# Pairwise field products on one core: rows walked in reverse, the second block's fields loaded in the first block's last row, the last output tile finished in two parts

### What does this kernel compute?

```python
row_idx, col_idx = np.triu_indices(16, k=1)
p = emb_inputs[:, row_idx]          # (2048, 120, 256), fp32
q = emb_inputs[:, col_idx]
out = jnp.einsum('bpe,pef->bpf', p, weight) * q + bias
```

### Which lines change?

Rows go from field 14 down to field 0, and the units of a row from j = 15 down, so a block's rows now have 1, 2, ... 15 units. Fields of block 0 are loaded one for each row, two rows ahead. Field j of block 1 is loaded in block 0's last row, behind the stores of the unit that used it last. The split of block 1's first row is done at block 0's last unit. The last output tile is multiplied, biased and stored in two halves.

```diff
+def row_field(row):
+    return ROWS - 1 - row % ROWS
...
+    for row in range(BLOCKS * ROWS):
+        i = row_field(row)
+        for j in range(FIELDS - 1, i, -1):
+            units.append(Unit(len(units), row // ROWS, i, j, row))
...
+LAST_USE = {u.j: u.n for u in UNITS if u.blk == 0}
+SPLIT_AT = {(LAST_OF_ROW if row == ROWS else FIRST_OF_ROW)[row - 1]: row for row in range(1, BLOCKS * ROWS)}
...
+def pieces(o):
+    if o < OUTS - 1:
+        return [(o, slice(0, COLS))]
+    return [(o + t, slice(BANK * t, BANK * (t + 1))) for t in range(TILES)]
...
             def load_field(blk, f):
...
+                if blk == 1 and f > 0:
+                    sp.wait_ge(multiplied, CHUNKS * (LAST_USE[f] + 1))
+                if blk == 1 and f == 0:
+                    sp.wait_ge(x_lo_ready, TILES * ROWS)
                 sp.dma_start(fields[:, f], x_cols[:, f, :, block_cols(blk)]).then_inc(field_landed[f], 16)
...
             load_weights(0)
             for t in range(TILES):
-                sp.dma_start(fields[:, 0, :, tile(t)], x_cols[:, 0, :, tile(t)]).then_inc(first_landed[t], 16)
-            load_field(0, 1)
+                sp.dma_start(fields[:, ROWS - 1, :, tile(t)], x_cols[:, ROWS - 1, :, tile(t)]
+                             ).then_inc(first_landed[t], 16)
+            load_weights(1)
+            load_field(0, ROWS)
+            load_field(0, ROWS - 2)
             sp.dma_start(biases[:], bt).then_inc(bias_landed, 16)
-            load_weights(1)
-            load_field(0, 2)
             load_weights(2)
-            load_field(0, 3)
             for u in UNITS:
                 n = u.n
+                if u.blk == 0 and u.first and u.i >= 2:
+                    load_field(0, u.i - 2)
                 if n + WBUFS < len(UNITS):
                     load_weights(n + WBUFS)
-                if u.blk == 0 and u.i == 0 and u.j + 3 < FIELDS:
-                    load_field(0, u.j + 3)
-
-                if u.blk == 0 and u.first and u.i >= 1:
-                    load_field(1, u.i - 1)
-                if u.blk == 1 and n == len(UNITS) // BLOCKS:
-                    load_field(1, ROWS - 1)
-                    load_field(1, ROWS)
                 store(n)
+                if u.blk == 0 and u.i == 0:
+                    load_field(1, u.j)
+                if u.blk == 0 and u.i == 0 and u.j == 1:
+                    load_field(1, 0)
...
-                if u.first and u.row + 1 < BLOCKS * ROWS:
-                    split_row(u.row + 1)
+                if u.n in SPLIT_AT:
+                    split_row(SPLIT_AT[u.n])
...
+                    for piece, cols in pieces(o):
+                        dve.wait_ge(matmul_done, piece + 1)
+                        nc.vector.tensor_tensor(staged[:, o % STAGES, cols], sums[:, o % SLOTS, cols],
+                                                fields[:, u.j, m, cols], ALU.mult).then_inc(multiplied, 1)
```

More of the change, by code:

```diff
@@ L28, with __init__ @@
 class Unit:
-    def __init__(self, n, blk, pair, i, j, row):
-        self.n, self.blk, self.pair, self.i, self.j, self.row = n, blk, pair, i, j, row
-        self.first = j == i + 1
+    def __init__(self, n, blk, i, j, row):
+        self.n, self.blk, self.i, self.j, self.row = n, blk, i, j, row
+        self.pair = i * (2 * FIELDS - 1 - i) // 2 + j - i - 1
+        self.first = j == FIELDS - 1
+def row_field(row):
+    return ROWS - 1 - row % ROWS
 def all_units():
     units = []
[L38 to L43, removed]
+    for row in range(BLOCKS * ROWS):
+        i = row_field(row)
+        for j in range(FIELDS - 1, i, -1):
+            units.append(Unit(len(units), row // ROWS, i, j, row))
     return units
@@ L110, in load_field @@
+                if blk == 1 and f == 0:
+                    sp.wait_ge(x_lo_ready, TILES * ROWS)
                 sp.dma_start(fields[:, f], x_cols[:, f, :, block_cols(blk)]).then_inc(field_landed[f], 16)
             def store(n):
+                u = UNITS[n]
                 for m in range(CHUNKS):
                     o = CHUNKS * n + m
[L115 to L118, removed]
+                    for piece, cols in pieces(o):
+                        sp.wait_ge(biased, piece + 1)
+                        sp.dma_start(out_cols[:, u.pair, m, block_cols(u.blk)][:, cols], staged[:, o % STAGES, cols]
+                                     ).then_inc(stored[o % STAGES], 16)
@@ L141, in _ @@
                 store(n)
+                if u.blk == 0 and u.i == 0:
+                    load_field(1, u.j)
+                if u.blk == 0 and u.i == 0 and u.j == 1:
+                    load_field(1, 0)
             for s in range(STAGES):
-                sp.wait_ge(stored[s], 16 * len(range(s, OUTS, STAGES)))
+                stores = sum(len(pieces(o)) for o in range(s, OUTS, STAGES))
+                sp.wait_ge(stored[s], 16 * stores)
         @block.tensor
@@ L164, in _ @@
                                                stop=(c == CHUNKS - 1 and w == LO))
-                    mm.then_inc(matmul_done, 1)
+                        if t == TILES - 1 or len(pieces(o)) > 1:
+                            mm.then_inc(matmul_done, 1)
         @block.scalar
@@ L175, in split_row @@
             def split_row(row):
-                blk, i = divmod(row, ROWS)
+                blk, i = row // ROWS, row_field(row)
                 if row >= 2:
@@ L179, in split_row @@
                 if row > 0:
-                    act.wait_ge(field_landed[i], 16 * blk + (16 if i > 0 else 0))
+                    act.wait_ge(field_landed[i], 16 * (blk + 1) if i < ROWS - 1 else 16)
                 for t in range(TILES):
@@ L198, in _ @@
                     column = CHUNKS * u.pair + m
-                    act.wait_ge(multiplied, o + 1)
-                    nc.scalar.activation(staged[:, o % STAGES], staged[:, o % STAGES], ACTF.Identity,
-                                         bias=biases[:, column:column + 1]).then_inc(biased, 1)
+                    for piece, cols in pieces(o):
+                        act.wait_ge(multiplied, piece + 1)
+                        nc.scalar.activation(staged[:, o % STAGES, cols], staged[:, o % STAGES, cols], ACTF.Identity,
+                                             bias=biases[:, column:column + 1]).then_inc(biased, 1)
         @block.vector
@@ L211, in split_row @@
             def split_row(row):
-                i = row % ROWS
+                i = row_field(row)
                 for t in range(TILES):
@@ L224, in _ @@
                     split_weights(u.n + 2)
-                if u.first and u.row + 1 < BLOCKS * ROWS:
-                    split_row(u.row + 1)
-                dve.wait_ge(field_landed[u.j], 16 * (u.blk + 1))
+                if u.n in SPLIT_AT:
+                    split_row(SPLIT_AT[u.n])
+                dve.wait_ge(field_landed[u.j], 16 * (u.blk + 1) if u.j != ROWS - 1 else 16 * u.blk)
                 for m in range(CHUNKS):
                     o = CHUNKS * u.n + m
-                    dve.wait_ge(matmul_done, o + 1)
                     if o >= STAGES:
                         dve.wait_ge(stored[o % STAGES], 16 * (o // STAGES))
-                    nc.vector.tensor_tensor(staged[:, o % STAGES], sums[:, o % SLOTS], fields[:, u.j, m],
-                                            ALU.mult).then_inc(multiplied, 1)
+                    for piece, cols in pieces(o):
+                        dve.wait_ge(matmul_done, piece + 1)
+                        nc.vector.tensor_tensor(staged[:, o % STAGES, cols], sums[:, o % SLOTS, cols],
+                                                fields[:, u.j, m, cols], ALU.mult).then_inc(multiplied, 1)
 def kernel(r_emb_inputs, L0_rec_weight, L0_rec_bias):
```

### Where does the old version spend its time?

The page is one execution under the profiler, slowest core; times in us unless marked ns, Lnnn a source line. Parts: engine busy times, 40 slices in busy tenths (PEclk is TensorE's granted clock), DMA queues, the critical chain, the costliest instruction groups (busy, mean ns, idle before and its releaser), DMA issues.

```text
span 1335.3 us, 14923 instructions
## 1 busy us (share of the span) xinstructions
PE 1311.9 (98%) x5760; PEld 1082.4 (81%) x5760; DVE 792.8 (59%) x780; ACT 735.1 (55%) x781; POOL 0.2 (0%) x4
## 2 busy tenths in 40 slices
PE   7899999999999999999999999999999999999998
PEld 6677888888888888888878888888888888888886
DVE  4446565656565665666656655656565665666666
ACT  4445555555555555555655555555555555555565
POOL 0000000000000000000000000000000000000000
PEclk9999999999999999999999999999999999999999
DMA  8997777777676777778887676666666666666665
GB/s 309 369 352 280 259 267 251 261 253 265 247 272 242 277 266 260 262 271 290 294 309 276 226 267 241 241 237 245 243 240 246 241 234 245 239 243 237 245 246 216
DMA packets 112870, 349.25 MB, mean 262 GB/s; under 512 B 12064, under 2 KB 12192, under 8 KB 112800
## 3 DMA queue, kind: packets, MB, share of 16 engines
q1 hardware_dynamic: 112800, 348.30, 73.3%
HBM read 96.59 MB, written 251.66 MB: 261 GB/s over the span
## 4 chain that ended last, share of the span: by engine, by line
PE 90%; DMA 4%; ACT 2%; DVE 2%; issue 1%; SPq 0%; DVEq 0%; ACTq 0%
PE sums L160 90%; DMA w_raw<-wt 4%; ACT staged L200 2%; DVE staged L233 1%; ACT w_split L173 1%; DVE x_split L215 1%; ACT x_split L184 0%; SPq L117 0%; SPq L110 0%; SPq L99 0%; SPq L122 0%; DVE w_split L207 0%; SPq L124 0%; DVEq L232 0%; ACTq L180 0%
## 5 line engine op out<-in xcount | busy, mean ns | idle before, releaser
L160 PE MATMUL sums<-x_split,w_split 128*128 128x512 f32 x5760 | 1311.9, 390 | 17.9 <-DVE x_split L215 9.6
L160 PEld LDWEIGHTS sums<-x_split,w_split 128*128 128x128 f32 x5760 | 1082.4, 188 | 246.9 <-issue 22.1
L200 ACT ACTIVATE staged<-staged,biases 128x1024 f32<-128x1024 f32 x480 | 550.8, 1153 | 558.0 <-DVE staged L233 557.8
L233 DVE TENSOR_TENSOR staged<-sums,fields 128x1024 f32<-128x1024 f32 x480 | 575.4, 1219 | 77.3 <-PE sums L160 75.7
L207 DVE TENSOR_TENSOR w_split<-w_raw,w_split 128x512 fp32r<-128x512 f32 x240 | 166.1, 692 | 450.7 <-ACT w_split L173 450.7
L173 ACT CAST w_split<-w_raw 128x512 fp32r<-128x512 f32 x240 | 145.6, 607 | 35.8 <-DMA w_raw<-wt 35.6
L215 DVE TENSOR_TENSOR x_split<-fields,x_split 128x1024 fp32r<-128x1024 f32 x60 | 70.9, 1222 | 10.2 <-ACT x_split L184 10.2
L184 ACT CAST x_split<-fields 128x1024 fp32r<-128x1024 f32 x60 | 59.9, 1046 | 2.6 <-DMA fields<-xt 2.6
L173 ACT ACT_TABLE_LOAD x1 | 1.3, 1283 | 0.7 <-PEq L250 0.7
L250 POOL MEMSET const-bfloat16-1.0<- 128x1 bf16 x1 | 0.1, 101 | 0.0
L250 POOL MEMSET const-uint8-127<- 128x1 uint8 x1 | 0.1, 101 | 0.0
## 6 DMA issues: line engine op xcount, KB each, us to landing
out<-staged SPq DMA_DIRECT2D x480, 512.0 KB, 2.9
w_raw<-wt SPq DMA_DIRECT2D x240, 256.0 KB, 3.8
fields<-xt SPq DMA_DIRECT2D x31, 1024.0 KB, 8.2
fields<-xt SPq DMA_DIRECT2D x2, 512.0 KB, 5.3
biases<-bt SPq DMA_DIRECT2D x1, 120.0 KB, 8.0
```

The costliest lines, as they stand in the source:

```text
L160: mm = pe.matmul(sums[:, o % SLOTS, tile(t)], w_split[:, u.n % WBUFS, w, c, P * m:P * (m + 1)], x_split[:, u.row % 2, x, c, tile(t)], star ...
L200: nc.scalar.activation(staged[:, o % STAGES], staged[:, o % STAGES], ACTF.Identity, bias=biases[:, column:column + 1]).then_inc(biased, 1)
L233: nc.vector.tensor_tensor(staged[:, o % STAGES], sums[:, o % SLOTS], fields[:, u.j, m], ALU.mult).then_inc(multiplied, 1)
```

### What were the times without the change?

| | before |
|---|---|
| time, median of 3 (range) | 1335.62 us (1334.8 to 1336.47) |
| the profiled execution: time, span | 1337.07 us, 1335.3 us |
| TensorE matmul busy | 1311.9 us (98%), 5760 matmuls |
| VectorE, ScalarE busy | 792.8 us (59%), 735.1 us (55%) |
| DMA | 348.3 MB on the queue, 262 GB/s mean |
| TensorE's idle time by what ended it | 9.6 us the splitting of x (two waits, longest 8.3 us), 7.5 us the multiply out of PSUM (7 waits) |

### What did the forecast say?

The prediction took TensorE to bound the kernel. Its terms, -9 us start, +12 last row, +1 border and -1.2 tail, summed to about +3 us, so 1338.5 us, range 1330 to 1346 us.

### What happened to the run time?

Run time went up by 1.4%.

The changed kernel takes 1355.7 us (1355.02 to 1357.7) against 1336.05 us: a ratio of 1.0144, 95% interval 1.0132 to 1.0155, so it is 19.6 us slower. The prediction was 1338.5 us, with a range from 1330 to 1346 us.

What follows compares the result with a forecast made beforehand.

Steps and rivals of the forecast that it cites:

- TensorE bounds the kernel; the rest lies at the edges: Whole kernel: TensorE, at 0.2265 us a matmul, takes 1305 us for 240 units; the other 31 us lie at the edges.
- The start would lose 13 us instead of 21.9: Kernel's start: short rows need fewer new fields, but the second row's early split makes TensorE wait about 4 us; 13 us lost.
- The last row would lose 12 us by bytes over bandwidth, 360 to 380 GB/s: Block 0's last row: 2.36 MB a unit takes 6.2 to 6.5 us against 5.44; 12 us lost after prefetched weights.
- The border would cost about 1 us more: Start of block 1: rows of one and two units run while the queue drains, costing about 1 us more.
- The tail would gain 1.2 us: After the last matmul: halving the multiply and bias, 1.23 and 1.15 us, saves 1.2 us.
- The other side, about 1331 us, if the three buffers carried the row: Block 0's last row: late loads have slack, three weight buffers lose only 5 us; about 1331 us; chance of faster 0.25.

### Why was the prediction wrong?

**Main cause.** The kernel became 19.6 us slower because the weights of block 0's last row queue behind a unit's stores and the second block's fields, and land too late for three buffers. They took 8.3 us to land. The loop in which landed weights are split, a unit two places earlier is multiplied, biased and stored, and only then the next weights are issued took some 14 us for two units that cost TensorE 10.9. With five raw weight buffers, so that weights are asked for two units earlier, and the row's transfers otherwise the same, the kernel took 1329.1 us, 26.6 us less than the change and 0.56% less than the kernel before. Measured against 0.2265 us a matmul, the last row and the border to block 1 lost 29 us in the change and about 2 us with five buffers.

**TensorE bounds the kernel; the rest lies at the edges.** Right: 0.2265 us a matmul held outside the start, the last row with its border, and the tail.

**The start would lose 13 us instead of 21.9.** Nearly right: 14.7 us.

**The last row would lose 12 us by bytes over bandwidth, 360 to 380 GB/s.** The size, 14.4 us, was near by luck; the reason was wrong. None of the rows that it was worked out from shows 360 to 380 GB/s. The row moved only 337 GB/s, and that rate was a result, not a limit: with the weights ahead of the field the same transfers moved 376 GB/s, and with five buffers 414 GB/s. With four fields at every second unit, the 14 us loop appeared at 251 to 288 GB/s. The prediction did say that weights queue directly behind the stores and the field, but gave this no price. The price could have been read from the kernel before: its chain of waits from 41 to 93 us goes round the same loop, at 13.05 us for two units, in the stretch where the prediction saw only the load of bytes on the queue.

The Trainium skill, HBM Reference, section "Specifications (TRN2)", gives about 358 GB/s as a core's share and about 425 GB/s for a core streaming alone. The 414 GB/s measured here comes near the second and goes past the first.

**The border would cost about 1 us more.** This step failed, and it makes 12 of the 17 us by which the forecast missed: the border between the blocks cost 14.6 us instead of 1.3. The prediction priced a queue that drains; what it left out is that late weights stop the split of the next row. In the programs of ScalarE and VectorE that split stands behind the split of the weights two units ahead. With rows of one and two units behind the border, it is needed at once, so late weights which TensorE could have waited for stop it now: 8.4 us, then a stretch at half clock and another stop of 2.0 us. Splitting block 1's first row three units earlier saved nothing clear (1355.2 us): a wait in the last row grew to 4.8 us, and the next row's split was waited for 7.3 us. With only four fields in the row, the last of them three units from its end, 6.8 us of waiting remained at the border; with the four moved forward it was 1.0 us and 1.6 us a unit later, though the total stayed at 1339.8 us, since a field at every second unit delayed the row instead.

The clock's part belongs to the same stops. Behind the 8.4 us TensorE was granted 0.50, the lower of its two levels, and 72 matmuls took 18.89 us instead of 16.3; behind the 2.0 us 31 took 8.94 us instead of 7.0. An estimate from these rows: of the 14.6 us, 10.4 are the two waits and about 4 the slower matmuls. The Trainium skill, TensorE: Matmul & The Clock Gate, section "Loop structure matters more than you think", shows a loop in which a long wait for DMA makes the matmuls behind it run cold; this trace agrees, with 0.50 granted behind the 8.4 us.

**The tail would gain 1.2 us.** Right: 1.0 us.

**The other side, about 1331 us, if the three buffers carried the row.** They don't; five do, at 1329.1 us. So with the reversed rows the gain at the start and the tail shows once weights come early enough.

**What stays open.** Not tried: five buffers without the reversal. The kernel before has the same loop in its first row, so the old order may gain from them too, and how much of the 1329.1 us is owed to the reversal is unknown.

### What carries over to other kernels?

A small load that every step needs, issued on the same queue as bulk transfers, took the bulk's time to land here (8.3 us, against 8.5 for a field four times its size); compare that time with how far ahead the load is issued, before dividing bytes by a bandwidth. A rate read in a stretch where engines and queue wait for each other may be a result of the loop and not a limit: here it rose from 337 to 414 GB/s with two more buffers. Before a bunch of transfers is moved to a quieter place, look at what comes right behind it: an engine whose program is late there hands its delay to the first piece of work that has no slack.

### What was not expected of the hardware?

With five weight buffers the queue carried 414 GB/s over 80 us, loads and stores mixed, where the kernel before had moved 349 GB/s from 20 to 100 us. With four fields in the row, a 256 KB load behind one 1 MB field and 1 MB of stores took 8.0 us to land, where such loads take 3.8 us in the median of the whole kernel. The queue's mean of 0.73 busy from 600 to 680 us hides this: around that load its engines were 0.97 busy.
